# One head in four is transposed as byte pairs and split by GpSimd, and TensorE's side jobs are issued as halves

### What is the reference?

```python
q = _fq_sym(q * scale, axis=-1); k = _fq_sym(k, axis=-1); v = _fq_sym(v, axis=2)
attn = softmax(einsum('bhqd,bhkd->bhqk', q, k).astype(float32), axis=-1)
attn = _fq_unsigned(attn, axis=-1)      # 0..255 times a row scale
out = einsum('bhqk,bhkd->bhqd', attn, v)
x = x + (out.reshape(B, N, C) @ Wp + bp)
x = x + ffn(_layernorm(x), w_gating, w_linear)
```

### Which lines change?

Tiles with T % 4 == 0 are "paired": ACT writes their integers as bytes, key r of an even 128-key block beside key r of the odd one, so that 16-bit words hold two keys. The DMA transposes 1024 words a row instead of 2048, and a GpSimd copy widens the bytes of the transposed words to 16 bits in `probT`. TensorE waits for the copy instead of the DMA. The weight loads and rounding on GpSimd are put in another order around these copies. Each tile of TensorE now has two slots for side jobs, one after the first score bank of the next tile and one after the next two, and each side job is cut in two, one half a slot.

```diff
+PAIRED = (0,)
...
+        wordsT = sb("wordsT", [P, 2, NT // 2, P], U16)
...
+        bytes_out = prob[:, :, :].rearrange("p b k -> p (b k)").bitcast(U8).rearrange(
+            "p (b h c r e) -> p b h c e r", b=PBUF, h=2, r=P, e=2)
+        halves_out = probT[:, :, :, :, :].rearrange("p g j k q -> p (g j k q)").bitcast(U16).rearrange(
+            "p (g j c e q) -> p g j c e q", g=GROUPS_KEPT, j=GROUP, e=2, q=P)
+        word_bytes = wordsT[:, :, :, :].rearrange("p b c q -> p (b c q)").bitcast(U8).rearrange(
+            "p (b c q e) -> p b c e q", b=2, q=P, e=2)
...
-                    wait(sp, s_pv, G - GROUPS_KEPT + 1)
-                    sp.dma_start_transpose(probT[:, G % GROUPS_KEPT, j, :, :], probh[:, j, :]).then_inc(s_probT[j], 16)
+                    if paired(T):
+                        i = pair_number(T)
+                        wait(sp, s_split, i - 1)
+                        sp.dma_start_transpose(wordsT[:, i % 2, :, :], prob[:, j, 0:KEYS // 2]).then_inc(s_probT[j], 16)
+                    else:
+                        wait(sp, s_pv, G - GROUPS_KEPT + 1)
+                        sp.dma_start_transpose(probT[:, G % GROUPS_KEPT, j, :, :], probh[:, j, :]).then_inc(s_probT[j], 16)
...
+                def split(G):
+
+                    for j in PAIRED:
+                        i = pair_number(GROUP * G + j)
+                        pool.wait_ge(s_probT[j], 16 * (G + 1))
+                        if j == 0:
+                            wait(pool, s_pv, G - GROUPS_KEPT + 1)
+                        nc.gpsimd.tensor_copy(halves_out[:, G % GROUPS_KEPT, j, :, :, :], word_bytes[:, i % 2, :, :, :]).then_inc(s_split, 1)
+
                 pool.wait_ge(s_bp, 16)
+                load_weights(0)
                 for t in range(NT):
-                    load_weights(2 * t)
+                    if t > 0:
+                        spread(t - 1)
                     if t + 1 < NT:
                         pool.wait_ge(s_qT, 2 * t + 2)
                         q_repeat(t + 1)
-                    if t > 0:
-                        spread(t - 1)
+                    split(NG * t)
                     round_weights(2 * t)
                     load_weights(2 * t + 1)
+                    split(NG * t + 1)
+                    round_weights(2 * t + 1)
+                    if t + 1 < NT:
+                        load_weights(2 * t + 2)
+                    split(NG * t + 2)
                     if t > 0:
                         store(t - 1)
-                    round_weights(2 * t + 1)
+                    split(NG * t + 3)
...
-                            pe.wait_ge(s_probT[j], 16 * (G + 1))
+                            if paired(GROUP * G + j):
+                                pe.wait_ge(s_split, pair_number(GROUP * G + j) + 1)
+                            else:
+                                pe.wait_ge(s_probT[j], 16 * (G + 1))
...
-                def jobs(t, h):
-
-                    if t > 0 and h == 0:
-                        pv_part(NG * t - 2, 2)
-                        pv_part(NG * t - 2, 3)
+                def jobs(t, h, s):
+
+                    at = 2 * h + s
+                    if t > 0 and at in (0, 1, 2):
+                        pv_part(NG * t - 2, at + 1)
...
-                        recip_rows(t - 1)
+                        recip_rows(t - 1, (0, 1))
+                    if t > 0 and at == 12:
+                        recip_rows(t - 1, (2, 3))
...
+                    if t > 0 and at in (21, 22, 23, 24):
...
-                        project(t - 1, 2 * h - 20)
-                        project(t - 1, 2 * h - 19)
+                        project(t - 1, at - 21)
...
                 for T in range(TILES):
                     scores(T, 3)
                     if T + 1 < TILES:
-                        for u in range(3):
-                            scores(T + 1, u)
-                    jobs(T // H, T % H)
+                        scores(T + 1, 0)
+                    jobs(T // H, T % H, 0)
+                    if T + 1 < TILES:
+                        scores(T + 1, 1)
+                        scores(T + 1, 2)
+                    jobs(T // H, T % H, 1)
...
-                    nc.scalar.activation(prob[:, T % PBUF, u * BANK:(u + n) * BANK], banks(T, u, n), ACT.Exp,
+                    if paired(T):
+                        out = bytes_out[:, T % PBUF, 0, 2 * u:2 * (u + n), :, :]
+                        src = banks(T, u, n).rearrange("p (c e r) -> p c e r", e=2, r=P)
+                    else:
+                        out, src = prob[:, T % PBUF, u * BANK:(u + n) * BANK], banks(T, u, n)
+                    nc.scalar.activation(out, src, ACT.Exp,
```

More of the change, by code:

```diff
@@ L51 @@
 HB = H // 2
+KEYS = T
+PAIRED = (0,)
 ROUND = 12582912.0
@@ L508, in attention @@
         s_probT = [sem(f"prob_transposed{i}") for i in range(PBUF)]
+        s_split = sem("pairs_split")
+        bytes_out = prob[:, :, :].rearrange("p b k -> p (b k)").bitcast(U8).rearrange(
[4 more added lines that the diff above has]
+            "p (b c q e) -> p b c e q", b=2, q=P, e=2)
         s_qrep, s_qT, s_q3T = sem("q_repeated"), sem("q_transposed_in_psum"), sem("q_transposed")
@@ L532, in first_least, with paired, pair_number @@
             return 2 if 4 * T % RING == 5 else 1
+        def paired(T):
+            return T % GROUP in PAIRED
+        def pair_number(T):
+            return T // GROUP * len(PAIRED) + T % GROUP
         def scored(T, u):
@@ L636, in pv_part, with recip_rows @@
                         last.then_inc(s_pv, 1)
-                def recip_rows(t):
-                    pe.wait_ge(s_rsum, t + 1)
-                    for g in range(NG):
+                def recip_rows(t, gs):
+                    if 0 in gs:
+                        pe.wait_ge(s_rsum, t + 1)
+                    for g in gs:
                         last = nc.tensor.matmul(pm[:, g * P:(g + 1) * P],
@@ L644, in recip_rows @@
                                                 ident[:, :], start=True, stop=True)
-                    last.then_inc(s_R, 1)
+                    if NG - 1 in gs:
+                        last.then_inc(s_R, 1)
                 def project(t, c):
@@ L654, in project, with q_transposes @@
                         last.then_inc(s_proj, 1)
-                def q_transposes(t, b):
-                    wait(pe, s_qrep, t)
-                    for h in range(HB):
+                def q_transposes(t, b, hs):
+                    if 0 in hs:
+                        wait(pe, s_qrep, t)
+                    for h in hs:
                         last = nc.tensor.transpose(pq[0:PARTS * HD, h, :],
                                                    qrep[:, b * HB + h, :, :].rearrange("t a d -> t (a d)"), identb[:, :])
-                    last.then_inc(s_qT, 1)
+                    if HB - 1 in hs:
+                        last.then_inc(s_qT, 1)
                 def scores(T, u):
@@ L673, in scores @@
                                      start=True, stop=True).then_inc(s_scores, 1)
-                def jobs(t, h):
-                    if t > 0 and h == 0:
-                        pv_part(NG * t - 2, 2)
-                        pv_part(NG * t - 2, 3)
-                    if h == 1 and t < NT:
-                        wait(pe, s_attn, NG * t - 1)
-                        q_transposes(t, 1)
-                    if t > 0 and h in (3, 4):
-                        if h == 3 and t < NT:
+                def jobs(t, h, s):
+                    at = 2 * h + s
+                    if t > 0 and at in (0, 1, 2):
+                        pv_part(NG * t - 2, at + 1)
+                    if t < NT and at == 3:
+                        wait(pe, s_attn, NG * t - 1)
+                        q_transposes(t, 1, range(0, HB // 2))
+                    if t < NT and at == 4:
+                        q_transposes(t, 1, range(HB // 2, HB))
+                    if t > 0 and at in (7, 8, 9, 10):
+                        if at == 7 and t < NT:
@@ L685, in jobs @@
                             pe.wait_ge(s_q3T, 2 * t + 2)
-                        if h == 3 and t == NT:
+                        if at == 7 and t == NT:
                             pe.wait_ge(s_attn, NG * t - 1)
-                        pv_part(NG * t - 1, 2 * h - 6)
-                        pv_part(NG * t - 1, 2 * h - 5)
-                    if t > 0 and h == 5:
+                        pv_part(NG * t - 1, at - 7)
+                    if t > 0 and at == 11:
                         pe.wait_ge(s_attn, NG * t)
-                        recip_rows(t - 1)
@@ L693, in jobs @@
-                    if t < NT and h in (7, 8):
-                        if h == 7 and t == 0:
+                        recip_rows(t - 1, (0, 1))
+                    if t > 0 and at == 12:
+                        recip_rows(t - 1, (2, 3))
+                    if t < NT and at in (15, 16, 17, 18):
+                        if at == 15 and t == 0:
                             pe.wait_ge(s_q3T, 2)
-                        if h == 7 and t > 0:
```

(47 more changed lines are left out.)

### Where does the old version spend its time?

How to read it: one execution, slowest core, us unless ns; L and a number is a source line. 1 busy time by engine, 2 the same in 40 slices (tenths; PEclk the granted TensorE clock), 3 DMA queues, 4 the chain that set the end, 5 groups by cost and what they waited for, 6 DMA issues and landing times. The chain is left out here.

```text
span 1312.6 us, 19771 instructions
## 1 busy us (share of the span) xinstructions
PE 1058.0 (81%) x6851; PEld 427.2 (33%) x6868; DVE 1071.2 (82%) x1932; ACT 859.7 (65%) x1449; POOL 599.0 (46%) x429
## 2 busy tenths in 40 slices
PE   8999977787777877788778876877777864699997
PEld 3444422233232332233233332323323222344443
DVE  4889988888888899888988888898888882667776
ACT  1121007877877777777777776777777772688886
POOL 1221616538475474846649475473766544000000
PEclk9999985565666657565565656556665675799999
DMA  8666218999999999999999999999999994800001
GB/s 256 129 153 147 77 48 164 182 183 182 191 181 170 176 192 175 174 184 185 185 178 179 190 183 170 171 179 179 180 182 185 168 198 78 320 1 33 33 0 64
DMA packets 596498, 203.67 MB, mean 155 GB/s; under 512 B 569264, under 2 KB 576432, under 8 KB 596400
## 3 DMA queue, kind: packets, MB, share of 16 engines
q1 hardware_dynamic: 587456, 177.51, 72.4%
q0 software_dynamic: 7936, 23.08, 6.6%
q10 hardware_dynamic: 1008, 1.84, 0.4%
HBM read 45.09 MB, written 14.68 MB: 46 GB/s over the span
## 5 line engine op out<-in xcount | busy, mean ns | idle before, releaser
L834 ACT ACTIVATE prob<-scores,bias,stats 128x1024 uint16<-128x1024 f32 (+2 forms) x512 | 612.2, 1200 | 219.2 <-DVE bias L784 218.4
L671 PE MATMUL scores<-k3T,q3T 96*128 96x512 bf16 x1024 | 466.6, 567 | 198.1 <-ACT prob L834 193.7
L773 DVE TENSOR_REDUCE least<-scores 128x1 f32<-128x1024 f32 (+1 forms) x256 | 291.6, 1139 | 6.5 <-PE scores L671 3.2
L780 DVE TENSOR_REDUCE least<-scores 128x1 f32<-128x512 f32 x256 | 176.5, 689 | 95.3 <-PE scores L671 93.0
L671 PEld LDWEIGHTS scores<-k3T,q3T 96*128 96x128 bf16 x1024 | 83.6, 113 | 477.8 <-ACT prob L834 431.8
L770 DVE TENSOR_REDUCE least<-scores 128x1 f32<-128x512 f32 (+1 forms) x256 | 194.1, 758 | 9.3 <-PE scores L671 8.7
L588 POOL TENSOR_SCALAR w_sig<-w_in 128x768 f32<-128x768 f32 x32 | 89.0, 2780 | 114.5 <-DMA x_scratch<-x 60.3
L631 PE MATMUL misc<-probT,vint 128*32 128x128 f16 x4096 | 130.5, 306 | 6.6 <-DMA probT<-prob 5.8
L631 PEld LDWEIGHTS misc<-probT,vint 128*32 128x32 f16 x4096 | 97.2, 137 | 105.6 <-issue 95.3
L784 DVE CUSTOM_DVE_ANT_0 moved<-least,stats 128x3 f32<-128x3 f32 x256 | 109.3, 427 | 9.0
L576 POOL DMA_DIRECT2D x_scratch<-x x16 | 8.7, 547 | 209.9 <-DVE x L754 194.0
(11 more groups left out here) (107 smaller groups left out, 1330.3 us busy)
## 6 DMA issues: line engine op xcount, KB each, us to landing
w_in<-in_L_ffn_w_gating_dram POOLq DMA_DIRECT2D x32, 256.0 KB, 5.9
x_in<-in_x_dram SPq DMA_DIRECT2D x16, 256.0 KB, 2.7
cols<-in_x_columns_dram SPq DMA_DIRECT2D x4, 1024.0 KB, 5.3
xres<-in_x_dram SPq DMA_DIRECT2D x16, 256.0 KB, 3.6
w_in<-in_L_ffn_w_linear_dram POOLq DMA_DIRECT2D x32, 128.0 KB, 6.3
probT<-prob SPq DMA_TRANSPOSE x256, 4.8
wg_scratch<-w_out POOLq DMA_DIRECT2D x32, 128.0 KB, 2.3
x_scratch<-x POOLq DMA_DIRECT2D x16, 256.0 KB, 4.5
```

Of the source, the lines that this page charges most:

```text
L671: nc.tensor.matmul(banks(T, u, 1), q3T[0:PARTS * HD, h, :], k3T[0:PARTS * HD, h, u * BANK:(u + 1) * BANK], start=True, stop=True).then_inc ...
L773: nc.vector.tensor_reduce(least[:, T % 2, 1:2], banks(T, n, 3 - n), axis=AX_X, op=ALU.max, negate=True).then_inc(s_least, 1)
L780: nc.vector.tensor_reduce(least[:, T % 2, 2:3], banks(T, 3, 1), axis=AX_X, op=ALU.max, negate=True).then_inc(s_least, 1)
L834: nc.scalar.activation(prob[:, T % PBUF, u * BANK:(u + n) * BANK], banks(T, u, n), ACT.Exp, bias=bias[:, T % PBUF:T % PBUF + 1], scale=sta ...
```

### How long did it take before?

| | |
|---|---|
| median of 3 runs | 1320.31 us (1314.19 to 1324.82) |
| profiled execution | 1314.74 us, span 1312.6 us |
| PE busy | 1058.0 us (81%) |
| DVE busy | 1071.2 us (82%) |
| ACT busy | 859.7 us (65%) |
| POOL busy | 599.0 us (46%) |
| granted TensorE clock, mean | 0.708 of full speed |

### Faster or slower?

New time over old: 1.0392, so slower.

The changed kernel took 1369.34 us (1368.17 to 1372.29, 4 runs) against 1317.25 us for the kernel before on the same chips: ratio 1.0392, 95% interval 1.0337 to 1.0446, so 52 us slower. All of it lies in attention: from the first bias operation to the last, the profiled execution took 891.1 us before and 951.5 us after. They answer to those in the earlier trace rows.

What follows compares the result with a forecast made beforehand. The prediction took attention's loop from bias through exponential, score bank and DVE reduction to the next bias as the bound, not one engine. Its sum was 1320 - 42 + 8 = 1286 us, range 1262 to 1318 us.

Steps and rivals of the forecast that it cites:

- Halving TensorE's jobs saves 42 us.: Attention, TensorE's side jobs: halves put half as much ahead of a score DVE awaits, saving some 42 us of 93 us waits.
- Each cast takes 2 us and fits on GpSimd.: Attention, GpSimd: 64 added copies of 2048 bytes at 2 us, 8 us a block on an engine 59% busy.
- If the casts hold the bias operation, 8 us.: Attention, DVE's bias operation, averaging 427 ns: if the added GpSimd copies hold it too, 8 us charged over the run.
- The relief of the DMA engines gains little by itself.: Attention's transposes: DMA share 0.98, TensorE waits only 5.8 us; byte pairs gain little but let a shorter loop be fed.
- The rival named, a cast of over 4 us that delivers late,: GpSimd: late heads to TensorE and a held bias, about 1345 us; slower by over 1% had chance 0.12.

### Why was the prediction wrong?

It forecast 1286 us, faster by some 31 us; measured were 1369.34 against 1317.25 us, 52 us slower.

**The main cause is two costs on the loop from bias to bias: GpSimd casts that hold the bias operation, and halved jobs that stand ahead of score banks DVE needs.** In the trace of the changed kernel the bias operation takes 43 us more than before and DVE's three reductions wait 19 us more, where the forecast had 8 us more and 42 us less. With the DMA transposes replaced by plain copies, the halves alone cost 23 us (1307.4 to 1330.3), the byte pairs alone 16 us (to 1323.5), both together 36.5 us (to 1344.0), close to their sum.

*"Halving TensorE's jobs saves 42 us."* The failed step is that the new first slot was counted as free. It lies between score bank one and banks two and three of the next tile, and DVE reduces these right after bank one. DVE's idle time before its last reduction did fall, from 95.3 to 61.2 us. The idle time before its first two reductions rose by 53 us, 40 of them at the second, so the halves lose more than they save. The test was where one half stands: in two kernels with plain copies that do each job in the same tile, putting half of it ahead of banks two and three instead of all behind bank three cost 18.4 us (1323.5 to 1341.9). The second reduction's idle time rose from 6.5 to 88.6 us, the last one's fell from 90.7 to 28.7 us, and the three together rose from 106.6 to 142.9 us.

The sum behind the 42 us priced two jobs: 1.2 us saved at each of a block's two projections and 0.6 us at its reciprocal rows (3 us a block, which over 16 blocks would be 48 us and not 42). Sorted by the side job that TensorE had done last ahead of the awaited bank, projections account for 34.7 us of waits before, 1.16 us for each of 30 tiles, so the 1.2 us saved would have been all of it. After the change they account for 33.7 us; the reciprocal rows gave back 7 us. The jobs that the sum left out lost more than that. Attention times V, in more tiles than any other job, went from 41.1 to 60.4 us, of which the last reduction's share fell from 38.0 to 17.8 us, and the query transposes from 9.8 to 28.1 us. The halves of attention times V also take longer by the trace, twice 0.62 us instead of 1.04 us.

*"Each cast takes 2 us and fits on GpSimd."* Both true: 1.9 us, GpSimd 72% busy, and no engine waited long for it. *"If the casts hold the bias operation, 8 us."* The mechanism was right, this term was mis-sized. The bias operation (0.22 us undisturbed) went from a mean of 427 to 594 ns, 43 us over 256 tiles, and 41 of them fell on 44 operations that ran beside a cast. One that started at 604.61, under a cast, ended with it, 1.71 us later. Cutting the casts to 16 elements took 32.6 us off the change with plain copies (1344.0 to 1311.4), with 29.5 us less in the bias operation.

The Trainium skill, page "SBUF — State Buffer", section "SBUF: two separate sides", calls the port pair that DVE and GpSimd share an exclusive lock, taken for a whole instruction by whichever starts first, and says that a DVE operation with two SBUF inputs contends for it with a GpSimd instruction that reads SBUF. The trace agrees for the casts: of 35 bias operations that began under one, 28 took over 0.3 us, and each of these ended 9 to 28 ns after the cast; DVE's reductions, which read PSUM, take 1140 and 686 ns after the change as against 1139 and 689 ns before. It differs in two places. A bias operation at 480.71 began 0.68 us ahead of a cast, while GpSimd issued DMAs, and still ended only after it, 2.62 us later. And under GpSimd's TENSOR_SCALAR, which reads SBUF too, the hold didn't last for the whole instruction. This is the changed kernel:

```profile
626.26 2.77 POOL L612 TENSOR_SCALAR w_neg<-w_in 128x768 f32<-128x768 f32 x1
...
627.01 0.22 DVE L834 CUSTOM_DVE_ANT_0 moved<-least,stats 128x3 f32<-128x3 f32 x1
```

Of 50 bias operations that began under a TENSOR_SCALAR of 2.1 to 2.8 us, none took over 0.82 us, and the 24 that took over 0.3 us ended some 0.84 us after it began. So what a GpSimd operation costs DVE can't be told from its length alone.

A rival for the whole loss is the clock: the granted clock was 0.60 of full speed before and 0.57 after (500 to 700 us). But at the same mean clock of 0.59 a block of 16 tiles lasted 55.8 us before (mean of 8) and 60.0 us after (mean of 3), so the loss stands without it.

*"The relief of the DMA engines gains little by itself."* Right. The DMA share in attention fell from about 1.0 to 0.8. Plain copies in place of the transposes, with a share of 0.48, made the kernel before only 10 us faster. A full DMA row with nobody waiting behind it was no bound, and no shorter loop came that needed feeding.

*The rival named, a cast of over 4 us that delivers late,* was not what happened: the kernel is slower although the casts are as short as forecast.

One explanation looked strong in the trace and was wrong as a cause. ACT's copies of TensorE's results kept their place while the jobs ended half a tile later, and ACT waited about 50 us for them in 700 us. Issuing every job half a tile earlier removed all these waits and gained 2 us; DVE's second reduction idled 40 us more instead, and its last 30 us less.

With the real transposes the loss is 52 us, with plain copies 36.5 us. The difference shows in the bias operation, 152.2 against 123.2 us. Casts ran beside about as many bias operations in both (44 and 45), but held them longer: 41.0 against 27.4 us. Nine in the real change began while GpSimd issued DMAs right ahead of a cast and waited through it, 22.4 us in all; with plain copies there were two, 5.0 us. The remaining 15 us lie in bias operations beside GpSimd's other operations. Why the operations of the two engines fell against each other this way with transposes in place stays open; no kernel varied it there.

### What carries over to other kernels?

When work is moved off one wait, list every consumer of what now stands behind it: a gap in an in-order engine is free only if nothing queued after it is wanted within the moved job's length. Sum an engine's idle time over all its waits before and after, since one relieved wait says nothing by itself. And price a helper engine's operation not only by its length and its slack, but by the chance that it holds a small operation on the critical loop: here 1.9 us casts, once in four tiles, cost about 0.5 us each. And before a saving is estimated for some of the moved jobs, price all of them: the most frequent one decided here.

### What did the runs show of the hardware?

In the changed kernel a DVE operation of 0.22 us with two SBUF inputs, started under a GpSimd cast of 1.9 us and more than 0.3 us before its end, ended within 28 ns of the cast's end (28 of 28). Started under a GpSimd TENSOR_SCALAR of 2.1 to 2.8 us it was held at most until 0.84 us after that began. Started while GpSimd issued DMAs right ahead of a cast, it waited through the cast too, for up to 2.6 us. The sum depends on how the two engines' operations fall against each other: among kernels with plain copies whose GpSimd did nearly the same work, it was 112.5, 123.2 and 128.4 us over 256 tiles.

The same 4096 matmuls of attention times V kept TensorE busy for 130.1 us when issued 32 at a time and for 153.4 us when issued 16 at a time (plain copies, mean granted clock 0.712 and 0.700). The exponential writes bytes at the same speed as 16-bit values (1201 against 1199 ns for 1024 elements), and the transpose of a row as 1024 words landed in 3.3 us, that of 2048 in 4.3 us.
